# A five-column head table on ScalarE's queue, and the loads behind it reordered

### Which function is being tuned?

```python
x = x + attn_a(layernorm(x))      # 16 heads of 64, one shared key/value head, 2 null keys
x = x + ffn(layernorm(x))         # 8 experts, top 2, hidden 176, plus a shared expert
x = x + attn_b(layernorm(x))      # one head of 128, causal
x = x + ffn(layernorm(x))

def attn_a(x):                    # x is already normed once
    k, v = split(x @ Wkv)         # 64 + 64, the null key and value put in front
    q = (layernorm(x) * gamma) @ Wq            # 128 -> 1024
    q = l2norm(q) * q_scale
    k = l2norm(k) * k_scale
    sim = 8.0 * q @ k.T           # causal mask, free inside the first 64
    return softmax(sim) @ v @ Wout
```

### Which lines change?

The head table loses its two row fields and is loaded on ScalarE's queue. The bound on the exponent is no longer computed from the rows: TensorE transposes `qk_scale`, broadcast along its free axis, and VectorE reduces the first 64 columns of the result; the factor 8 is already in `qk_scale`. On VectorE `qk_scale` is computed ahead of the copy into `xaT`, and TensorE's transpose stands ahead of the second spins. The query weights come in pieces of 256, 256 and 512 columns with the key and value weights behind the first. GpSimd issues the expert weights behind the third group's query norms. Two counts of spins go down (20 to 17, 10 to 6).

```diff
@@ -37,7 +37,7 @@
 AX = mybir.AxisListType
 
 
-HEAD = [("qs", 1), ("ks", 1), ("gamma", 1), ("bq", 1), ("bk", 1), ("qs_row", DH), ("ks_row", DH)]
+HEAD = [("qs", 1), ("ks", 1), ("gamma", 1), ("bq", 1), ("bk", 1)]
 KVW = [("wkv", 2 * DH), ("nullpad", 2 * DH), ("key_eps", BLOCKS)]
 LATE = [("gate", EXPERTS), ("ebias", TILES * EXPERTS), ("sup", 2 * P),
         ("wqb", P), ("wkb", P), ("wvb", P), ("bv", P)]
@@ -70,7 +70,7 @@
 
 
 
-SPINS_START, SPINS_COPY, SPINS_QUERIES, SPINS_X, SPINS_HOP, SPINS_NORM, SPINS_EXP = 20, 10, 4, 3, 3, 3, 5
+SPINS_START, SPINS_COPY, SPINS_QUERIES, SPINS_X, SPINS_HOP, SPINS_NORM, SPINS_EXP = 17, 6, 4, 3, 3, 3, 5
 SPINS_SIMS, SPINS_LATE = 14, 14
 
 UNITS = [1, 2, 5, 3, 4, 6]
@@ -91,7 +91,8 @@
 
         s_ld_x, s_ld_head, s_ld_kvw, s_ld_wout, s_ld_late, s_ld_half, s_ld_sdn = [
             sem("load_" + n) for n in ("x", "head", "kvw", "wout", "late", "half", "sdn")]
-        s_ld_wq = [sem(f"load_wq{i}") for i in range(2)]
+        s_ld_wq = [sem(f"load_wq{i}") for i in range(3)]
+        s_qk_rows = sem("qk_rows")
         s_stored = sem("stored")
         s_consts, s_idle, s_ident = sem("consts"), sem("idle"), sem("ident")
         s_bn, s_mv, s_ve, s_rstd = sem("bn"), sem("mv"), sem("ve"), sem("rstd")
@@ -170,7 +171,6 @@
         xaT = sb("xaT", [P, BLOCKS * P])
         xgT = sb("xgT", [P, SEQ])
         qk_scale = sb("qk_scale", [P, 1])
-        bound = sb("bound", [P, DH])
         bound_max = sb("bound_max", [P, 2])
         shift = sb("shift", [P, 1])
         kv = sb("kv", [P, BLOCKS, 2 * DH])
@@ -240,10 +240,10 @@
         @block.sync
         def _(sp):
             sp.dma_start(x[:], x_in.rearrange("(t p) d -> p t d", p=P)).then_inc(s_ld_x, 16)
-            sp.dma_start(wq[:, 0:512], wq_in[:, 0:512]).then_inc(s_ld_wq[0], 16)
-            sp.dma_start(head[:], head_in).then_inc(s_ld_head, 16)
+            sp.dma_start(wq[:, 0:256], wq_in[:, 0:256]).then_inc(s_ld_wq[0], 16)
             sp.dma_start(kvw[:], kvw_in).then_inc(s_ld_kvw, 16)
-            sp.dma_start(wq[:, 512:], wq_in[:, 512:]).then_inc(s_ld_wq[1], 16)
+            sp.dma_start(wq[:, 256:512], wq_in[:, 256:512]).then_inc(s_ld_wq[1], 16)
+            sp.dma_start(wq[:, 512:], wq_in[:, 512:]).then_inc(s_ld_wq[2], 16)
             sp.dma_start(wout[:], wout_in).then_inc(s_ld_wout, 16)
             sp.dma_start(late[:], late_in).then_inc(s_ld_late, 16)
             sp.dma_start(sdn[:], sdn_in).then_inc(s_ld_sdn, 16)
@@ -303,13 +303,13 @@
                                                    pattern=[[0, HEADS], [1, ENDS]], channel_multiplier=-1)
                 last.then_inc(s_mask, 1)
 
-            pool.wait_ge(s_ld_wq[1], 16)
-            pool.dma_start(half[:], half_in).then_inc(s_ld_half, 16)
             query_norms(0)
             key_norms()
             query_norms(1)
             key_rstds()
             query_norms(2)
+            pool.wait_ge(s_ld_wq[2], 16)
+            pool.dma_start(half[:], half_in).then_inc(s_ld_half, 16)
             for j in range(3):
                 mask(j)
             query_norms(3)
@@ -378,19 +378,17 @@
             for t in range(TILES):
                 ts(normed[:, t], x[:, t], mv[:, t, 0:1], None, ALU.subtract).then_inc(s_normed[t], 1)
             ts(floor[:], mv[:, :, 1], L2_FLOOR2 * (1 + LN_EPS), L2_FLOOR2 * LN_EPS ** 2, ALU.mult, ALU.add).then_inc(s_floor, 1)
+            dve.wait_ge(s_ld_head, 16)
+            nc.vector.scalar_tensor_tensor(qk_scale[:], hd("qs"), SIM_SCALE, hd("ks"), op0=ALU.mult,
+                                           op1=ALU.mult).then_inc(s_qk_scale, 1)
             dve.wait_ge(s_xaT_psum, 2)
             dve.wait_ge(s_consts, 2)
             nc.vector.tensor_copy(xaT[:, NULLS:NULLS + SEQ], ring[3][:, 0:SEQ]).then_inc(s_xaT, 1)
-            dve.wait_ge(s_ld_head, 16)
-            nc.vector.scalar_tensor_tensor(qk_scale[:], hd("qs"), SIM_SCALE, hd("ks"), op0=ALU.mult,
-                                           op1=ALU.mult).then_inc(s_qk_scale, 1)
-            tt(bound[:], hd("qs_row"), hd("ks_row"), ALU.mult).then_inc(s_shift_chain, 1)
-
+            dve.wait_ge(s_qk_rows, 1)
+            nc.vector.tensor_reduce(bound_max[:, 0:1], tr[:, 0:DH], AX.X, ALU.max, apply_absolute_value=True).then_inc(s_shift_chain, 1)
             dve.wait_ge(s_shift_chain, 1)
-            nc.vector.tensor_reduce(bound_max[:, 0:1], bound[:], AX.X, ALU.max, apply_absolute_value=True).then_inc(s_shift_chain, 1)
+            ts(bound_max[:, 1:2], bound_max[:, 0:1], -1.0, EXP_ROOM, ALU.mult, ALU.add).then_inc(s_shift_chain, 1)
             dve.wait_ge(s_shift_chain, 2)
-            ts(bound_max[:, 1:2], bound_max[:, 0:1], -SIM_SCALE, EXP_ROOM, ALU.mult, ALU.add).then_inc(s_shift_chain, 1)
-            dve.wait_ge(s_shift_chain, 3)
             ts(shift[:], bound_max[:, 1:2], 0.0, None, ALU.min).then_inc(s_shift, 1)
 
             def key_vars():
@@ -633,6 +631,7 @@
         @block.scalar
         def _(act):
             activate = nc.scalar.activation
+            act.dma_start(head[:], head_in).then_inc(s_ld_head, 16)
             act.wait_ge(s_consts, 1)
             activate(psums[:, 0:1], neghalf[:, 0:1], ACT.Exp)
             act.wait_ge(s_ld_head, 16)
@@ -750,8 +749,8 @@
             def project_queries(g):
                 if g == 0:
                     pe.wait_ge(s_xgT, 1)
-                if g % 2 == 0:
-                    pe.wait_ge(s_ld_wq[g // 2], 16)
+                if g < 3:
+                    pe.wait_ge(s_ld_wq[g], 16)
                 if g == 1:
                     pe.wait_ge(s_xaT, 1)
                 for t in range(TILES):
@@ -888,6 +887,8 @@
                 for t in range(TILES):
                     last = nc.tensor.transpose(dst[:, t * P:(t + 1) * P], normed[:, t], ident)
                 last.then_inc(s_xaT_psum, 1)
+            pe.wait_ge(s_qk_scale, 1)
+            nc.tensor.transpose(tr[:, 0:P], qk_scale[:].to_broadcast([P, P]), ident).then_inc(s_qk_rows, 1)
             spin(SPINS_COPY)
             project_queries(0)
             project_keys()
@@ -899,6 +900,7 @@
             project_queries(1)
             project_queries(2)
             project_queries(3)
+            pe.wait_ge(s_shift_chain, 1)
             spin(SPINS_QUERIES, tr)
             transpose_queries(0)
             transpose_keys()
```

### What does the profiler show before the change?

The page is one execution under the profiler, slowest core; times in us unless marked ns, Lnnn a source line. Parts: engine busy times, 40 slices in busy tenths (PEclk is TensorE's granted clock), DMA queues, the critical chain, the costliest instruction groups (busy, mean ns, idle before and its releaser), DMA issues.

```text
span 71.9 us, 1623 instructions; the slowest of 8 cores (70.1 to 71.9 us)
## 1 busy us (share of the span) xinstructions
PE 62.2 (87%) x611; PEld 50.5 (70%) x611; DVE 45.1 (63%) x151; ACT 31.2 (43%) x80; POOL 24.6 (34%) x56
## 2 busy tenths in 40 slices
PE   3996299949997979999999989999949999899950
PEld 2674299838685867897899867679737767597740
DVE  0062429699749599609553686997742658889920
ACT  5200232983782997950000334485213522529810
POOL 5300046899495712980000087100120004750000
PEclk9999999999999999999999999999999999999999
DMA  0948951996000000000000000000000000000002
GB/s 0 98 102 251 363 227 36 141 200 131 5 0 0 0 0 0 9 0 0 0 9 0 0 0 5 0 0 9 0 0 0 0 0 0 5 0 0 9 0 73
DMA packets 1704, 3.01 MB, mean 42 GB/s; under 512 B 160, under 2 KB 1056, under 8 KB 1696
## 3 DMA queue, kind: packets, MB, share of 16 engines
q1 hardware_dynamic: 1552, 2.05, 10.8%
q0 software_dynamic: 144, 0.85, 6.6%
HBM read 3.62 MB, written 0.13 MB: 52 GB/s over the span
## 4 chain that ended last, share of the span: by engine, by line
PE 68%; DMA 9%; ACT 7%; DVE 5%; issue 4%; POOL 2%; SPq 1%; DVEq 0%; ACTq 0%
PE ring L742 24%; PE two L742 19%; DMA head<-in_head 9%; PE yb L742 8%; PE ring L977 5%; PE tr L742 4%; PE tr L859 3%; ACT qsq L648 2%; PE ring L946 1%; ACT xT L702 1%; POOL rstd L269 1%; DVE centred L547 1%; DVE tT L553 1%; ACT p L669 1%; POOL p L294 1%
## 5 line engine op out<-in xcount | busy, mean ns | idle before, releaser
L742 PE MATMUL ring<-idle 128*128 128x256 bf16 x66 | 9.6, 303 | 1.1 <-DVE idle L373 1.1
L269 POOL TENSOR_TENSOR rstd<-ve,neghalf 128x2 f32<-128x2 f32 x3 | 2.1, 704 | 23.5 <-DVE ve L358 23.5
L742 PEld LDWEIGHTS ring<-idle 128*128 128x128 bf16 x66 | 7.1, 109 | 2.5 <-DVE idle L373 1.1
L742 PE MATMUL two<-vals,p 128*64 128x65 f32 x192 | 6.9, 225 | 0.2 <-POOL p L294 0.2
L283 POOL TENSOR_TENSOR rn<-ss,neghalf 128x8 f32<-128x8 f32 x4 | 6.6, 1646 | 0.8 <-DVE ss L445 0.6
L742 PEld LDWEIGHTS two<-vals,p 128*64 128x64 f32 x192 | 6.1, 137 | 0.9 <-issue 0.5
L669 ACT ACTIVATE p<-ring,shift 128x508 f32<-128x508 f32 x8 | 5.1, 684 | 3.7 <-PE ring L742 3.7
L742 PE MATMUL ring<-q,k_hi 128*128 128x508 f32 (+3 forms) x14 | 5.2, 381 | 1.0 <-issue 1.0
L294 POOL TENSOR_SCALAR_AFFINE_SELECT p<-p 128x128 f32<-128x128 f32 (+1 forms) x16 | 4.3, 294 | 5.0 <-ACT p L669 4.8
L713 ACT ACTIVATE hr<-two 128x512 bf16<-128x512 f32 x8 | 4.6, 596 | 3.0 <-PE two L742 2.8
L742 PE MATMUL ring<-q,k_lo 128*128 128x508 f32 (+3 forms) x14 | 4.9, 372 | 0.0
(11 more groups left out here) (192 smaller groups left out, 150.1 us busy)
## 6 DMA issues: line engine op xcount, KB each, us to landing
half<-in_half POOLq DMA_DIRECT2D x1, 832.0 KB, 8.1
wq<-in_wq SPq DMA_DIRECT2D x2, 256.0 KB, 6.1
wout<-in_wout SPq DMA_DIRECT2D x1, 512.0 KB, 7.5
late<-in_late SPq DMA_DIRECT2D x1, 396.0 KB, 8.0
kvw<-in_kvw SPq DMA_DIRECT2D x1, 129.5 KB, 6.5
x_sb<-in_x SPq DMA_DIRECT2D x1, 128.0 KB, 2.7
sdn<-in_sdn SPq DMA_DIRECT2D x1, 128.0 KB, 7.7
out<-x_sb SPq DMA_DIRECT2D x1, 128.0 KB, 1.9
```

What stands on the lines that cost most here:

```text
L269: nc.gpsimd.tensor_tensor(rstd[:], ve[:], neghalf[:, 0:TILES], ALU.pow).then_inc(s_rstd, 1)
L742: return nc.tensor.matmul(out_, lhsT, rhs, start=start, stop=stop, skip_group_check=True)
```

### How fast was the old version?

| | before |
|---|---|
| time, median of 3 runs | 73.9 us (73.85 to 74.05) |
| the profiled execution's own time | 73.7 us |
| its span on the slowest core (7) | 71.9 us; all cores 70.1 to 71.9 |
| granted TensorE clock | 1.0 on seven cores, 0.996 on one |
| TensorE, matmuls busy | 62.2 us (87%) |
| VectorE, ScalarE, GpSimd busy | 45.1, 31.2, 24.6 us |
| data moved by DMA | 3.01 MB |

### What was predicted before the run?

The prediction took the kernel's front to be bound by a transfer, the late head table, not an engine. It summed 73.9 - 2.2 (earlier first projection) + 0.2 (later loads) = 71.9 us, range 71.3 to 73.1.

### What happened to the run time?

Change in run time: -2.6%.

| | before | after |
|---|---|---|
| time, median | 73.97 us (73.85 to 74.55, 4 runs) | 72.18 us (72.08 to 72.24, 4 runs) |
| ratio to before | | 0.9741 (95% interval 0.9688 to 0.9794) |
| the profiled execution's own time | 73.7 us | 72.24 us |
| span of the slowest core | 71.9 us (core 7) | 70.4 us (core 4) |
| spans of all cores | 70.1 to 71.9 us | 69.1 to 70.4 us |

The kernel is 1.8 us faster by the medians, 1.5 us by the two profiled executions. In some executions single cores or a whole die show a lower granted clock and the time is longer; medians and ranges here take in every execution, ratios leave the slow ones out, so a ratio can differ from the quotient of two medians.

The account below looks back on a forecast made before the run.

Parts of the forecast that it names:

- a late table in front of the first query projection: Kernel front: head table, 6.26 us in the chain, lands at 8.02; issued first on its own queue, near 3.5 to 4.5.
- A shift of the first projection reaches the end almost whole: From 8.57 us on the chain is engine work nearly without gaps, so an earlier first projection carries through to the end.
- The projection starts near 6.4 us: TensorE, after transposes, one more transpose (0.15 us) and six spins (0.75), starts the first query projection at 6.4, not 8.57.
- a net 2.0 us (2.2 less 0.2): Whole kernel: 2.2 us gained at the first projection, 0.2 us taken back by late weights or x.
- The 0.2 us for x held back by the table's small rows and for late key and value weights: Front loads: key and value weights, needed at about 7.5, or the table's small rows beside x may each take back 0.2 us.
- expected near 5.2 to 6.0: Landing time in us of the first query-weight piece, half of what landed at about 6.9 before.
- The expert issue falls into the idle time ahead of the first mask: GpSimd: 0.77 us expert-weight issue moves into 0.90 us idle before the first mask; weights land near 25 us, needed after 44.

### Why was the prediction nearly right, and where its sum was not?

The forecast was 71.9 us, in a range of 71.3 to 73.1; measured were 72.18 us. The mechanism, a late table in front of the first query projection, was right; the time was met more closely than the step that should give it, and that part is luck (below).

**The cause.** The main cause of the gain is that the slowest cores no longer wait for the head table. Before, it landed up to 6.3 us after its issue, at 8.0 us of the span; now it lands 2.2 to 2.9 us after an issue at 0.8 us, and no core waits for it. With the table's issue moved to ScalarE's queue and nothing else changed, the kernel before took 72.91 us in place of 73.97: 1.06 of the 1.79 us by the medians (0.6 us by the ratio of that run, 0.9918, whose interval allows 0.1 to 1.1 us). Whether the queue or the place at its head did it was not separated. The rest is the spins and the loads: with the old spin counts put back the kernel after took 72.71 us (0.53 us more), with the old pieces and the early expert issue 72.6 us (0.42 us more). The pieces sum to 2.01 us, more than 1.79. They need not add up: the slowest core is held by one thing at a time. The table at its old width, with the old bound, cost nothing that the time shows: four of six executions took 72.14 to 72.57 us.

**"A shift of the first projection reaches the end almost whole": right.** From the first weighing of the values (`two<-vals,p`) to the end, the slowest core took 52.1 us before and 52.0 us after. The profiled pair moved 1.36 us at the first projection (8.57 to 7.21 us), 1.45 us at the first weighing and 1.5 us at the end.

**"The projection starts near 6.4 us": the step that was mis-sized.** The prediction took TensorE to be free there, after the transposes, the new transpose and six spins. On the slowest core the projection started at 7.21 us, 0.8 us late, so 1.36 us were gained and not 2.2. Two terms make that up. x landed 3.07 us after its issue instead of 2.7, TensorE waited 0.34 us for the centred x, and the transposes started at 5.26 us instead of 4.86: 0.40 us. The four transposes, from the first to the next work, took 6.14 - 5.26 = 0.88 us instead of 0.47: 0.41 us. One of them took 421 ns there, against 272 ns in the kernel before (first line before, core 7; second after, core 4; duration ns min/median/max):

```profile
L889 PE MATMUL ring<-moved,normed x4: 270/272/301, 4.9 to 5.2; 128*128 128x128 f32 x4
L888 PE MATMUL ring<-moved,normed x4: 421/421/447, 5.3 to 5.9; 128*128 128x128 f32 x4
```

The transpose of the scales and six spins took 1.07 us (6.14 to 7.21), as much as the forecast has from 5.33 us, where the work behind the transposes began before, to 6.4. The granted clock is recorded as 1.00 in this stretch, so it is the durations that tell: TensorE was still at its starting pace, about half of the later one (17 spins in 3.81 us, 0.22 us each, against ten in 1.25 us). The prediction priced the transposes by a core and an execution in which the pace had already risen.

**Why the total came closer than that step: luck.** The forecast had a net 2.0 us (2.2 less 0.2) and the first projection moved 1.36, a miss of 0.64 us; the time missed by 0.28. The sum started at the median, 73.9 us, though its rows came from an execution of 73.7 us; the profiled pair's times differ by 0.1 us more than their first projections; and the profiled execution of the kernel after lies 0.06 us above its median.

**The 0.2 us for x held back by the table's small rows and for late key and value weights: right in kind for x, nothing for the weights.** In the mean of eight cores x landed 2.40 us after its issue before and 2.65 us after; with the full-width table beside it, on the kernel before, 2.94 us. The key and value weights landed by 6.8 us on the slowest core and were used at 8.08, and TensorE waited for them on no core. The Trainium skill, page "DMA: Bandwidth & Descriptors", section "Issuing engines are not separate DMA queues", has the DMAs of all issuing engines run on the same 16 engines and interleave; the later x agrees. The table's earlier place came at the expense of x.

**One core was read where the maximum of eight was asked.** The sum started from the slowest core, and was right that it waited for the table. But on two of eight cores nothing waited for it, and TensorE stood idle behind it on four only. On five of the eight the twenty slow spins held the transposes to 5.36 us; on one of those the input had been ready at 4.31. The prediction counted the four spins fewer behind the transposes, and gave the three fewer ahead of them no term. In the kernel after, with 17 spins ahead, the transposes started at 4.64 to 5.26 us.

**The query weights "expected near 5.2 to 6.0": about right.** On the slowest core the three pieces landed 4.5 to 5.0 us after their issues; the first, issued at 1.27, was there at 5.8 to 6.3 us, and on no core did TensorE wait. The piece size matters by more than was said: with the query weights in halves again (and the expert weights issued early), TensorE stood idle for the first half until 7.3 and 7.4 us on the two slowest cores, 1.16 and 0.62 us long.

**"The expert issue falls into the idle time ahead of the first mask": right.** It took 0.77 us where 0.90 us had been idle, and left 0.18 us. The weights landed 8.3 us after 16.73, at 25.0 us, as expected, and were first used at 43.9.

**What was not weighed: the spins' other duty.** Taking the spins away without moving the table does not leave the kernel as it was. With only the two spin counts lowered the kernel before took 77.29 us against 74.04 beside it (ratio 1.051). On the two cores where the table came last TensorE stood still 1.92 and 2.15 us and then ran at a granted clock of 0.50, the 1.2 GHz level, for nearly 7 us on the first and 3.4 us on the second. Nine of ten executions with the lower counts had a core at 0.955 or lower; of 30 of the kernel before, six had one at 0.977 or lower. So the lower spin counts pay only because the table is early, and the prediction had no term for it. How the spins keep the clock up is not shown: in the profiled execution of the kernel before TensorE stood still 1.99 us with all its spins in place, and kept 1.00.

### What carries over to other kernels?

When the metric is the slowest of several cores, read the front of every core before pricing a load: what holds the slowest core may hold only a few of eight, and the gain ends where the next holder stands. Small things that many steps need (scales, biases) go early; at the head of a second queue the table here cost x 0.25 us, and 0.54 us at its full width; a load that is late only on some cores is still on the path. Idle matmuls that bridge a wait are a cost once the wait is gone and a protection while it is there, so change them together with the wait and never first.

### What did the runs show of the hardware that was not expected?

The same load, in the same place of the same queue, landed 3.6 to 6.3 us after its issue on the eight cores of one execution of the kernel before. Moved to the head of ScalarE's queue the same load landed in 2.4 to 3.1 us, and cut to five columns in 2.2 to 2.9 us.

TensorE's records give a granted clock of 1.00 from the start, while its first matmuls of 256 columns took 0.22 us each (all 20 of them on core 0 of the kernel before) and later ones 0.125 us. The pace rose between about 4 and 6.5 us of the span, on different cores at different times, so the same four transposes took 0.60 to 1.09 us.

The clock fell behind a standstill of about 2 us in one execution and not behind a longer one in another. With the low spin counts and the late table, core 0 idled 1.92 us and core 7 2.15 us in one execution, and both fell to 0.50; in another, core 4 idled 2.95 us and kept 1.00. The fall came 0.3 to 0.7 us after TensorE had started again (restarts at 8.71 and 8.84 us, mean granted clock 0.85 and 0.67 in the stretch from 9.0 to 9.5, 0.50 in the next). The Trainium skill, page "TensorE: Matmul & The Clock Gate", section "Part 1: The HAM clock gate", has the array gated to 1.2 GHz when TensorE has been idle; the granted 0.50 behind the standstills of 1.92 and 2.15 us agrees in kind. The 1.00 kept behind 2.95 us shows that the length of such a standstill alone did not decide it here. What made the difference between the two executions stays open.
